# Attention scores contracted in two 64-row halves of the TensorE array

## What was changed

Each score matmul contracts 64 partitions in place of 128: rows 0 to 63 write one PSUM bank of the unit, rows 64 to 127 the other. `kbd` holds the heads of one half only (4 in layer 0, 2 in layer 1) and serves both halves, with a mask that is the sum of the old mask's two halves. In layer 0 a unit is still two matmuls of 308 columns; in layer 1 it is four of 154 columns in place of two of 308, and its heads lie in another order, which `weigh_v` follows. The scratch space of `kbd` shrinks to half, so the buffers after it move.

```diff
 ATT = {
-    0: dict(H=16, hpc=8, units=4, mask_val=1e12),
-    1: dict(H=8, hpc=4, units=2, mask_val=1e9),
+    0: dict(H=16, hpc=8, hph=4, units=4, mask_val=1e12),
+    1: dict(H=8, hpc=4, hph=2, units=2, mask_val=1e9),
 }
...
+        halfmask = {0: sb("halfmask0", [P, 4]), 1: sb("halfmask1", [P, 2])}
...
-         ) = carve([P, TPB, D], [P, NC, S], [Z, D], [P, NC, Z], [P, NC, S], [P, NC, 8 * Z], [Z, 16 * 17], [Z, 16 * 17],
+         ) = carve([P, TPB, D], [P, NC, S], [Z, D], [P, NC, Z], [P, NC, S], [P, NC, HG * Z], [Z, 16 * 17], [Z, 16 * 17],
...
+                link(pool.tensor_tensor(halfmask[L][:], headmask[L][:, 0:n // 2], headmask[L][:, n // 2:n], ALU.add))
...
-                    for g in range(2):
-                        if L == 0:
-                            lhs, rhs = qT[:, u % 2, (u // 2) * P:(u // 2 + 1) * P], kbd[:, u % 2, g * GZ:(g + 1) * GZ]
-                        else:
-                            lhs, rhs = qT[:, g, u * P:(u + 1) * P], kbd[:, g, 0:GZ]
-                        ins = pe.matmul(ps[:, 2 * buf + g, 0:GZ], lhs, rhs, start=True, stop=True)
+                    chunks, j, w = ([u % 2], u // 2, hph * Z) if L == 0 else (range(NC), u, hph * Z)
+                    for i, c in enumerate(chunks):
+                        for g in range(2):
+                            rows = slice(64 * g, 64 * g + 64)
+                            ins = pe.matmul(ps[:, 2 * buf + g, i * w:(i + 1) * w], qT[rows, c, j * P:(j + 1) * P],
+                                            kbd[rows, c, 0:w], start=True, stop=True)
                     ins.then_inc(A["s_ps", L], 1)
...
-                            h = (u % 2) * 8 + g * HG + k if L == 0 else g * HG + k
+                            h = (u % 2) * 8 + g * HG + k if L == 0 else (k // 2) * 4 + g * 2 + k % 2
...
-                hm = headmask[L]
+                hm = halfmask[L]
...
-                            out=kbd[:, c, 0:hpc * Z].rearrange("p (h z) -> p h z", h=hpc),
-                            in0=ps[:, 7, c * Z:(c + 1) * Z].unsqueeze(1).broadcast_to([P, hpc, Z]), scalar=bk[:, c:c + 1],
-                            in1=hm[:].unsqueeze(2).broadcast_to([P, hpc, Z]), op0=ALU.add, op1=ALU.mult)
+                            out=kbd[:, c, 0:hph * Z].rearrange("p (h z) -> p h z", h=hph),
+                            in0=ps[:, 7, c * Z:(c + 1) * Z].unsqueeze(1).broadcast_to([P, hph, Z]), scalar=bk[:, c:c + 1],
+                            in1=hm[:].unsqueeze(2).broadcast_to([P, hph, Z]), op0=ALU.add, op1=ALU.mult)
```

More of the change, by code:

```diff
@@ L694, in _ @@
             for L in (0, 1):
-                U, H, hpc = (ATT[L][k] for k in ("units", "H", "hpc"))
+                U, H, hph = (ATT[L][k] for k in ("units", "H", "hph"))
                 d = D // H
```

## The computation

```python
# layer 0
qry = (layernorm(x) @ w_q + b_q).reshape(B, S, H, d)          # H = 16, d = 16
key, val = jnp.split(ctx @ w_kv + b_kv, 2, axis=-1)           # Z = 77 context rows
logits = jnp.einsum('bshd,bzhd->bhsz', qry, key) - causal_mask
out = jnp.einsum('bhsz,bzhd->bshd', softmax(logits), val).reshape(B, S, F) @ w_out + b_out
x = x + tanh(g_xattn[0]) * out
x = x + tanh(g_ffn[0]) * top1_expert_ffn0(layernorm(x))
# layer 1: H = 8, d = 32, scores scaled, an additive mask, no output projection
x = x + tanh(g_xattn[1]) * attention1(layernorm(x), ctx)
x = x + tanh(g_ffn[1]) * top1_expert_ffn1(layernorm(x))
```

## Where the time went without the edit

| | |
|---|---|
| time, median of 3 runs | 1123.42 us (1117.48 to 1124.66) |
| the profiled execution: span | 1118.8 us |
| TensorE matmul busy | 1007.5 us (90%) |
| TensorE weight load busy | 891.8 us (80%) |
| VectorE busy | 641.7 us (57%) |
| ScalarE busy | 461.0 us (41%) |
| GpSimd busy | 310.0 us (28%) |
| share of the ending chain on TensorE / VectorE | 71% / 14% |
| of which the score matmuls (line 755) | 7% |

### One profiled run, no edit

How to read it: one execution, slowest core, us unless ns; L and a number is a source line. 1 busy time by engine, 2 the same in 40 slices (tenths; PEclk the granted TensorE clock), 3 DMA queues, 4 the chain that set the end, 5 groups by cost and what they waited for, 6 DMA issues and landing times.

```text
span 1118.8 us, 24415 instructions
## 1 busy us (share of the span) xinstructions
PE 1007.5 (90%) x6840; PEld 891.8 (80%) x6841; DVE 641.7 (57%) x1874; ACT 461.0 (41%) x1088; POOL 310.0 (28%) x523
## 2 busy tenths in 40 slices
PE   4999999999999964999999999958999999929995
PEld 3788888888888854999999999837888888827774
DVE  2667777777777643333323333136899989745552
ACT  1344444444444412444454444413444434306663
POOL 3111212212221131222222223110133323235774
PEclk9999999999999956999999999979999999758998
DMA  6112211123111004110111101021122221032331
GB/s 189 51 51 77 93 59 59 59 70 102 64 59 50 11 24 113 39 33 30 38 34 38 33 29 32 5 78 34 50 68 68 68 65 59 20 91 80 101 104 37
DMA packets 57099, 66.10 MB, mean 59 GB/s; under 512 B 12894, under 2 KB 50903, under 8 KB 57056
## 3 DMA queue, kind: packets, MB, share of 16 engines
q1 hardware_dynamic: 48176, 46.77, 14.3%
q0 software_dynamic: 6816, 16.86, 4.2%
q10 hardware_dynamic: 2064, 1.98, 0.6%
HBM read 45.69 MB, written 21.72 MB: 60 GB/s over the span
## 4 chain that ended last, share of the span: by engine, by line
PE 71%; DVE 14%; issue 7%; POOL 2%; ACT 2%; DMA 1%; DVEq 1%; ACTq 1%; SPq 0%; POOLq 0%
PE ps L947 16%; PE ps L958 15%; PE ps L778 10%; PE ps L755 7%; PE ps L724 5%; PE ps L764 4%; PE ps L736 2%; DVE scratch L1062 2%; PE ps L797 2%; PE ps L739 2%; DVE scratch L1058 2%; DVE scratch L1034 2%; PE ps L822 2%; PE ps L933 1%; PE ps L810 1%
## 5 line engine op out<-in xcount | busy, mean ns | idle before, releaser
L947 PEld LDWEIGHTS ps<-scratch 128*128 128x128 f32 x1560 | 186.4, 195 | 17.3 <-issue 8.2
L947 PE MATMUL ps<-scratch 128*128 128x128 f32 x1560 | 193.3, 280 | 3.9 <-ACT scratch L663 3.0
L778 PEld LDWEIGHTS ps<-scratch 77*128 77x128 f32 x1536 | 189.0, 197 | 6.0 <-DVE scratch L1076 1.6
L778 PE MATMUL ps<-scratch 77*128 77x17 f32 (+1 forms) x1536 | 185.1, 267 | 1.0 <-DVE scratch L1076 0.5
L958 PE MATMUL ps<-w2sb,scratch 128*128 x780 | 185.0, 384 | 0.5 <-ACT scratch L671 0.5
L958 PEld LDWEIGHTS ps<-w2sb,scratch 128*128 128x128 f32 x780 | 142.2, 190 | 22.6 <-issue 1.8
L671 ACT ACTIVATE scratch<-ps,b1T 128x128 f32<-128x128 f32 x390 | 109.4, 379 | 115.7 <-PE ps L958 115.5
L420 POOL TENSOR_TENSOR scratch<-scratch,eps 128x1 f32<-128x1 f32 (+1 forms) x142 | 26.6, 187 | 415.9 <-DVE scratch L1014 143.2
L755 PE MATMUL ps<-scratch 128*128 128x308 f32 x384 | 124.9, 450 | 8.4 <-DVE scratch L1034 6.0
L552 ACT ACTIVATE scratch<-ps 77x512 f32<-77x512 f32 x192 | 103.5, 589 | 48.8 <-PE ps L764 47.7
L1318 DVE TENSOR_SCALAR scratch<-scratch 128x256 f32<-128x256 f32 x78 | 32.3, 414 | 152.2 <-PE ps L933 139.4
(11 more groups left out here) (141 smaller groups left out, 1301.5 us busy)
## 6 DMA issues: line engine op xcount, KB each, us to landing
scratch<-slot_rows SPq DMA_DIRECT2D x78, 129.0 KB, 2.1
w1sb<-in_L_ffn_w_dram SPq DMA_DIRECT2D x16, 512.0 KB, 4.4
w2sb<-in_L_ffn_w_dram SPq DMA_DIRECT2D x16, 512.0 KB, 5.2
xres<-in_x_dram SPq DMA_DIRECT2D x16, 256.0 KB, 5.0
xres<-x_between_layers SPq DMA_DIRECT2D x16, 256.0 KB, 2.7
scratch<-in_ctx_dram SPq DMA_DIRECT2D x32, 77.0 KB
w1sb<-in_L_ffn_W_dram SPq DMA_DIRECT2D x16, 128.0 KB, 2.1
w2sb<-in_L_ffn_W_dram SPq DMA_DIRECT2D x16, 128.0 KB, 2.1
```

Source lines behind the costliest of these rows:

```text
L778: ins = pe.matmul(ps[:, 6, h * (d + 1):(h + 1) * (d + 1)], pt_sb[g][:, k, :], vaug[:, h * (d + 1):(h + 1) * (d + 1)], start=True, stop=True)
L947: ins = pe.matmul(ps[:, 2 * r + n // 4, (n % 4) * P:(n % 4 + 1) * P], w1_tile[:, k, n * P:(n + 1) * P], f_xT[:, k, :], start=(k == 0), sto ...
```

## Measured

The edit hardly moved the run time (+0.46%).

The changed kernel takes 1125.39 us (median of 20 runs, 1116.77 to 1134.78) against 1119.43 us before (1117.48 to 1124.66): a ratio of 1.0046, 95% interval 1.0027 to 1.0066. The ratio is taken over fast runs alone, without one slow run of the changed kernel, 1134.78 us. It was forecast at 1111 us and came out a little slower. The profiled executions span 1118.8 us before and 1120.7 us after.

The account below looks back on a forecast made before the run. The prediction took TensorE to set the pace in the first attention layer. Overlap in layer 0 (-17), layer 1 (-5), key matrix (-7) and row-use boundaries (+16) summed to -13 us: 1111 us, range 1085 to 1142.

Parts of the forecast that it names:

- counts nearly in full: First attention layer: TensorE sets the pace, busy 366.66 of 375.00 us at clock 0.98, so its savings and additions count.
- The strongest way to the other side: Score units: no overlap, 192 boundaries at 0.17 us cost 33 us, less 7: 1149 us; slower by over 1%: 0.28.
- The overlap: Layer 0 score units: only the inner pair of four instructions overlaps, three steps for four; 64 x 0.26 = 17 us saved.
- The boundary between 128-row and 64-row use: Around each score unit: the pipeline probably runs empty at entry and exit; 96 x 0.17 = 16 us come back.
- The narrow key matrix: Each batch: VectorE's 1.63 and 0.98 us halve, TensorE's waits of 0.20 and 0.29 us vanish; some 7 us saved.
- Layer 1: Layer 1's 32 score units: about 0.9 us each against 1.04, saving 32 x 0.15 = 5 us.
- eight weight loads of 0.11 us: Layer 1 score units: eight half-width instructions are limited by their weight loads to about 0.9 us a unit.

## Review

### Why the prediction was wrong

The forecast was 1111 us, faster by 1%; the kernel took 1125.39 us, a ratio of 1.0046 (1.0027 to 1.0066).

**The main cause.** The shorter score matmuls brought TensorE's granted clock down from 2.4 to 1.2 GHz in layer 0. In the 14 steady batches of the profiled execution it ran at 1.2 GHz for 41.0 us, where the kernel before had none; by estimate that costs 20.5 us, more than the 16.1 us that the same batches had gained. Each fall began at the query projection or in the 17-column value matmuls just ahead of it, at the end of a stretch of router matmuls, transposes and value matmuls in which one score unit is the only long streamer. Three kernels show that shortening that unit is the cause, and no property of half-row use. With that one unit of each layer-0 batch back at 128 rows the kernel took 1106.72 us, without a fall in those batches. With the same unit left in half rows but computed twice, which only adds work, it took 1114.88 us; its trace, of an execution of 1107.85 us, again has no fall there. With the unit of the original kernel cut to half, over 128 rows, the falls appeared (52.6 us) and it took 1142.97 us, 24 us more than before though it does less. Not told apart is how much is the shorter stream and how much the gap of 0.06 us (0.26 in the cut original) that the shorter unit leaves behind it. Idle time in sum is not it: between 45 and 360 us TensorE idles 2.76 us in the changed kernel and 4.90 us in the kernel before.

**The step that failed.** The prediction took it that what the change saves on TensorE "counts nearly in full", since TensorE is busy 366.66 of 375.00 us at a clock of 0.98. The busy share was right and the clock of the kernel before was right; but the clock was taken as given, and it fell from 1.00 to 0.93 in the steady batches of layer 0 when the matmuls were shortened. The sum had no term for it. The strongest way to the other side was put down to halves that don't overlap, which did not happen.

**The terms of the sum held in size.** The overlap was forecast at 0.26 us a unit in layer 0, from one overlapping pair among the four instructions and so three steps of 0.26 us; a unit went from 1.04 to 0.71 us, or 0.33, in another way, with two pairs and so two longer steps of about 0.36 us. That the two come near each other is partly luck. The boundary between 128-row and 64-row use was estimated at 0.17 us a unit; the neighbours grew by 0.10 us ahead of a unit and 0.06 us behind it. The Trainium skill has that a change of tiling mode drains the engine ("TensorEngine Tiling (Array Packing)", "Key Properties"); these 0.16 us fit that. The narrow key matrix was forecast at 7 us (16 times 0.20 + 0.29 us is 7.8); alone it took the kernel from 1120.43 to 1110.24 us, 10 us. A batch without a fall went from 23.57 to 22.52 us.

**Layer 1.** Forecast at 5 us for the overlap plus its share of the key matrix's 7; it gained 3.2 us. Its units were forecast at 0.9 us, held there by eight weight loads of 0.11 us (0.97 / 8 is 0.12); they took 0.72, so the loads set no such limit. But between 735 and 965 us the time at 1.2 GHz rose from 23.7 to 36.6 us, which by the same estimate takes about 6.4 us back.

**What stays open.** The kernel with one unit put back has the changed kernel's layer 1, but had 59.3 us at 1.2 GHz there, and the one with the doubled unit, which has it too, 36.4. Why the falls in layer 1 differ so between kernels that run the same code there was not found; each figure is of one execution.

### What to carry to other kernels

Where TensorE is the limit, read the granted clock by stage and by stretch, and ask of each stretch what is left in it after the change: shortening the one long matmul among many short ones can cost more at the lower clock than it saves, as it did here. After the change look first for an untouched group whose mean has grown, as the query projection's did from 413 to 477 ns. Take the gain where the stretch is dense, and leave the long streamer where it is thin: three units in halves and one whole gave 1106.72 us, all four in halves 1125.39 us.

### What the runs showed of the hardware

- The clock falls although TensorE is not idle for long: it was busy 3.94 of 4.00 us ahead of a fall. The Trainium skill ties falls in a loop to gaps in which TensorE idles ("TensorE: Matmul & The Clock Gate", "HAM oscillation — how this bites in real kernels"); here they came behind a gap of 0.06 us, so a full row of matmuls doesn't rule a fall out.
- Adding matmuls whose result is written twice made the kernel 10 us faster (1125.39 to 1114.88 us), and leaving some out made it 24 us slower (1119.29 to 1142.97 us).
- Two fp32 matmul instructions on the two 64-row halves run side by side: four instructions of 308 columns hold TensorE for 0.71 us in place of 1.04, and eight of 154 columns for 0.72.
- One visit to half-row use costs its neighbours about 0.16 us: transposes ahead of it grew from 0.87 to 0.97 us, those behind it from 0.22 to 0.28 us.
- With the halves and the wide key matrix the kernel took 1148.0 us, with the halves and the narrow one 1125.39 us. The wide one brings back a wait of 0.2 us in layer 0 and goes with more time at 1.2 GHz (58.0 against 41.0 us there, 78.3 against 36.6 in layer 1); that the wait is what brings it is not shown.
